# Separate lists of work for steps 1 to 3, 4 to 6 and each own tile of a recurrent layer

## The edit

The one list for steps 1 to 6 becomes two (`first_steps` and `history`), and the one for the own tiles becomes two (`own_front` for step 7, `own_step` for step 8). All lists, on TensorE, ScalarE, VectorE, GpSimd and the DMA queue, have their calls in another order. The first own tile's bonus and diagonal products move from the start of step 8 to the end of step 7, and the second's from the start of step 9 to the end of step 8. TensorE's calls for expert unit 6 are all in step 9, where lora, diff and down used to be in step 10; `down(7)` moves from behind the last chunk to the fifth of eight. Fillers on oW: from two in each of steps 2 to 6 and three in each of steps 7 and 8, to five in each of steps 2 and 3 and none after. The maths is unchanged. The core of a diff of some 1,900 lines:

```diff
+                miu(0)
+                if rec:
+                    keep_clock(1, w["oW"], DOWN)
                 if chain:
                     chain_p(2)
+                if rec:
+                    keep_clock(1, w["oW"], DOWN)
+                if chain:
                     from_values(3)
                     chain_sa(2)
+                if rec:
+                    inv_x(1)
+                    gram(2, False)
+                if chain:
                     chain_inc(2)
-                if rec:
-                    inv_x(1)
-                if front:
-                    miu(1)
+                miu(1)
                 if chain:
                     chain_p(3)
+                if rec:
+                    keep_clock(1, w["oW"], DOWN)
+                    keep_clock(1, w["oW"], DOWN)
...
+                if chain:
+                    chain_inc(7)
+
+            def history(step):
+                if step in UNITS:
+                    base(UNITS[step], 0)
                 chain_p(0)
-                keep_clock(1, w["oW"], ZB)
+                gram(0, False)
                 from_values(1)
                 chain_sa(0)
-                gram(0, rec_own)
-                if rec_own:
-                    gram_own(0)
-                mix(True)
-                keep_clock(1, w["oW"], ZB)
+                mix(False)
                 chain_inc(0)
+                gram(1, False)
+                chain_p(1)
+                from_values(2)
+                chain_sa(1)
                 miu(0)
-                gram(1, rec_own)
-                if rec_own:
-                    gram_own(1)
-                chain_p(1)
+                chain_inc(1)
...
@@ -909,149 +961,224 @@
                 keys_to_tokens(1)
                 ahead(from_values, 0)
                 chain_sa(7)
-                keep_clock(1, w["oW"], DOWN)
+                v_(0)
+                chain_inc(7)
+                bonus_()
+                diag()
+                own_g_B()
+                v_(1)
+
+            def own_step(step):
+                chain_p(0)
+                gram(0, True)
+                gram_own(0)
+                from_values(1)
+                mix(True)
+                chain_sa(0)
+                gram(1, True)
+                chain_inc(0)
+                gram_own(1)
+                miu(0)
+                chain_p(1)
+                miu(2)
+                inv_x(1)
+                from_values(2)
...
+                chain_p(6)
+                inv_off(4)
+                from_values(7)
+                keys_to_tokens(0)
+                keys_to_tokens(1)
+                chain_sa(6)
+                v_(1)
+                chain_inc(6)
+                bonus_()
+                chain_p(7)
+                ahead(from_values, 0)
+                chain_sa(7)
                 own_g_B()
                 chain_inc(7)
+                diag()
 
             def experts_step():
-                behind(diag)
-                behind(bonus_)
-                base(4, 0)
                 chain_p(0)
                 y_state(0)
+                base(4, 0)
                 from_values(1)
+                gram(0, True)
                 chain_sa(0)
                 chain_inc(0)
-                gram(0, True)
                 gram_own(0)
                 base(4, 1)
                 chain_p(1)
...
+                chain_inc(7)
                 y_values(7)
-                chain_inc(7)
+                y_after(4)
                 y_after(5)
-                base(6, 1)
                 y_after(6)
                 y_after(7)
...
-                o_(0, 0)
+                zt_(0, 1)
                 chain_p(6)
                 y_state(6)
                 y_values(4)
@@ -1059,19 +1186,16 @@
                 chain_sa(6)
                 y_values(5)
                 chain_inc(6)
-                zt_(0, 1)
+                o_(0, 1)
                 chain_p(7)
                 y_state(7)
+                chain_sa(7)
                 y_values(6)
                 y_after(4)
-                chain_sa(7)
                 y_values(7)
                 y_after(5)
                 y_after(6)
                 y_after(7)
-                o_(0, 1)
...
-                if steps["front_own"] >= 0:
-                    return own_front(step, steps["rec_own"] >= 0)
-                history(step, step <= TILES, step >= 2, step >= 3)
+                if step == FIRST_OWN + 2:
+                    return own_step(step)
+                if step == FIRST_OWN + 1:
+                    return own_front(step)
+                if step <= 3:
+                    return first_steps(step, step >= 2, step >= 3)
+                history(step)
 
...
                 new_state(3)
-                v8_(0, 1)
-                group_norm(0, 1)
+                hidden(7)
                 new_state(4)
                 centre(1, 0)
-                new_state(5)
                 o_read(0, 0)
                 v8_(1, 0)
-                hidden(7)
+                new_state(5)
+                group_norm(1, 0)
                 new_state(6)
-                group_norm(1, 0)
+                o_read(0, 1)
+                experts_out(1)
                 centre(1, 1)
-                o_read(0, 1)
                 v8_(1, 1)
-                experts_out(1)
                 group_norm(1, 1)
```

More of the change, by code:

```diff
@@ L684, in ahead, with first_steps @@
                 begin(now[0])
-            def history(step, front, rec, chain):
+            def first_steps(step, rec, chain):
                 if step == 1:
@@ L802, in history @@
                     chain_sa(6)
+                if step in LN_STEP:
+                    xt_(LN_STEP[step][-1])
                 if step in UNITS:
@@ new lines, in history @@
+                if step in UNITS:
+                    base(UNITS[step], 1)
+                chain_p(2)
+                gram(2, False)
+                inv_x(1)
+                from_values(3)
+                chain_sa(2)
+                if step in UNITS:
+                    lora(UNITS[step])
+                chain_inc(2)
+                miu(1)
+                chain_p(3)
+                gram(3, False)
+                from_values(4)
+                chain_sa(3)
+                kW(0)
+                kW(1)
@@ new lines, in history @@
+                chain_inc(3)
+                wk_A()
+                chain_p(4)
+                gram(4, False)
+                inv_off(1)
+                from_values(5)
+                chain_sa(4)
+                wk_B()
+                chain_inc(4)
+                inv_x(2)
+                chain_p(5)
+                a_B()
+                from_values(6)
+                chain_sa(5)
+                inv_off(2)
+                if step in UNITS:
+                    diff(UNITS[step])
+                chain_inc(5)
@@ L1309, in history @@
                     sa_out(3)
+                if step == 1:
+                    std(1)
+                if step == 2:
+                    exps(0)
                 if rec:
@@ L1386, in own_front @@
                 p_out(2)
+                sa_out(2)
+                p_out(3)
+                pack_gram(2)
+                sa_out(3)
+                if step in UNITS:
+                    relu(1, UNITS[step])
+                pack_gram(3)
+                ha()
+                p_out(4)
+                hwk()
+                sa_out(4)
+                sig_()
+                p_out(5)
+                kraw_()
+                sa_out(5)
+                agate_()
+                nrm_()
+                p_out(6)
@@ new lines, in history, with own_front @@
+                pack_gram(4)
+                keys_out(0)
+                sa_out(6)
+                if step in UNITS:
+                    relu(2, UNITS[step])
+                if step > 1 and step in STATS_STEP:
+                    std(STATS_STEP[step][0])
+                p_out(7)
+                sa_out(7)
+                rootd_()
+                ar0()
+                if step in LN_STEP:
+                    xnc_e(LN_STEP[step][-1])
+                v_e()
+                keys_out(1)
+            def own_front(step):
+                p_out(0)
+                mixt_e()
+                mixt_f()
+                sa_out(0)
+                pack_gram(0)
+                p_out(1)
+                pack_gram(1)
+                sa_out(1)
+                p_out(2)
+                sa_out(2)
+                pack_gram(2)
+                p_out(3)
+                sa_out(3)
+                ha()
+                p_out(4)
+                hwk()
+                pack_gram(3)
+                sa_out(4)
+                sig_()
+                kraw_()
+                p_out(5)
+                pack_gram(4)
+                agate_()
+                sa_out(5)
+                nrm_()
+                p_out(6)
+                sa_out(6)
+                rootd_()
+                hg()
+                r_e()
+                p_out(7)
+                sa_out(7)
+                ar0()
+                keys_out(1)
```

(228 more changed lines are left out.)

898 lines of the change are left out of this document (453 added, 445 removed).

## The program it belongs to

```python
# w, kk, v, k and a_gate come from mixed inputs through small matmuls ("front")
def step(S, inp):                      # 2048 times, one after the other, for each head
    rt, dt, kt, vt, at, bt = inp
    sa = jnp.einsum('bhij,bhj->bhi', S, at)
    S = S * dt[:, :, None, :] + sa[..., None] * bt[:, :, None, :] + vt[..., None] * kt[:, :, None, :]
    y = jnp.einsum('bhij,bhj->bhi', S, rt)
    return (S, y)
...
bonus = ((rh * kh * x_time).sum(-1, keepdims=True) * vh).reshape(Bn, Tn, Cn)
out = (y + bonus) * g @ oW.T
...
xn = _layernorm(x, axis=-1)
s = attn(xn)
g = _silu(ffn(xn))                     # top-2 of 8 experts, shared wi and wo, LoRA by expert
x = x + s * g
```

## Where the time went without the edit

| | before |
|---|---|
| median of 3 runs | 418.56 us (416.35 to 420.45) |
| the profiled execution's own time | 416.64 us |
| span of its slowest core, which the page shows | 414.8 us |
| TensorE (PE) busy | 356.9 us, 86% |
| VectorE (DVE) busy | 256.2 us, 62% |
| ScalarE (ACT) busy | 164.4 us, 40% |
| GpSimd (POOL) busy | 148.2 us, 36% |
| mean granted TensorE clock, slowest core | 0.903 |
| chain that ended last | PE 81%, issue 9%, DVE 6%, ACT 4% |
| filler matmuls on oW (L315), steps 2 to 8 | 32 passes of 379 ns at the median |

### Profiler output for the unedited kernel

How to read it: one execution, slowest core, us unless ns; L and a number is a source line. 1 busy time by engine, 2 the same in 40 slices (tenths; PEclk the granted TensorE clock), 3 DMA queues, 4 the chain that set the end, 5 groups by cost and what they waited for, 6 DMA issues and landing times.

```text
span 414.8 us, 21434 instructions; the slowest of 8 cores (409.3 to 414.8 us)
## 1 busy us (share of the span) xinstructions
PE 356.9 (86%) x9508; PEld 260.5 (63%) x9508; DVE 256.2 (62%) x599; ACT 164.4 (40%) x411; POOL 148.2 (36%) x184
## 2 busy tenths in 40 slices
PE   7687699799988998998889999978698687888994
PEld 5455467567666776776667667746476565665673
DVE  4647999857786776558454885947355242235364
ACT  3353547425633741554045326621254120213341
POOL 1203443632363276227422555314452224210311
PEclk9886989959999997999599999989988776998997
DMA  7960100112011111111110111011110111101101
GB/s 171 310 196 20 34 4 14 28 25 49 18 24 26 26 24 24 24 25 26 24 24 14 25 27 25 14 25 27 25 26 11 28 25 23 29 21 25 26 19 39
DMA packets 39564, 16.26 MB, mean 39 GB/s; under 512 B 35184, under 2 KB 37552, under 8 KB 39216
## 3 DMA queue, kind: packets, MB, share of 16 engines
q1 hardware_dynamic: 39040, 14.43, 14.0%
q10 hardware_dynamic: 432, 0.46, 0.4%
HBM read 7.52 MB, written 0.52 MB: 19 GB/s over the span
## 4 chain that ended last, share of the span: by engine, by line
PE 81%; issue 9%; DVE 6%; ACT 4%; ACTq 0%
PE ps L541 9%; PE ps L644 6%; PE ps L442 5%; PE ps L359 4%; PE ps L585 4%; PE ps L366 4%; PE ps L419 4%; PE ps L597 4%; PE ps L385 4%; PE ps L315 4%; PE ps L472 3%; PE ps L567 3%; PE ps L431 3%; PE ps L558 3%; PE ps L458 2%
## 5 line engine op out<-in xcount | busy, mean ns | idle before, releaser
L1536 POOL TENSOR_TENSOR bk<-bk,tot 128x512 f32<-128x512 f32 x40 | 53.2, 1329 | 56.0 <-PE ps L541 55.8
L1543 POOL TENSOR_TENSOR dec<-state,tot_chunk 128x128 f32<-128x128 f32 x63 | 31.7, 503 | 112.4 <-DVE state L1915 112.4
L1107 ACT ACTIVATE pp<-ps 128x64 f32<-128x64 f32 x64 | 14.2, 223 | 101.3 <-PE ps L585 101.3
L541 PE MATMUL ps<-bk,ar 64*32 64x32 f32 x3200 | 41.9, 203 | 13.9 <-issue 11.8
L1915 DVE TENSOR_TENSOR state<-dec,ps 128x128 f32<-128x128 f32 x63 | 17.9, 285 | 53.1 <-PE ps L644 52.4
L541 PEld LDWEIGHTS ps<-bk,ar 64*32 64x32 f32 x3200 | 36.4, 114 | 21.4 <-issue 15.7
L1860 DVE COPY_PREDICATED gq<-c_mask_g,ps 128x256 f32<-128x256 int32 (+1 forms) x40 | 25.8, 646 | 25.9 <-PE ps L541 25.6
L1104 ACT ACT_TABLE_LOAD x30 | 38.5, 1283 | 0.5
L1872 DVE TENSOR_TENSOR ar<-ar,tot 128x256 f32<-128x256 f32 (+1 forms) x40 | 31.0, 776 | 8.8 <-PE ps L541 8.8
L1738 DVE SCALAR_TENSOR_TENSOR mtmp<-ps,prm,dx 128x256 f32<-128x256 f32 x72 | 30.0, 474 | 7.4 <-PE ps L419 7.3
L1107 ACT ACTIVATE zs<-ps 128x64 f32<-128x64 f32 x64 | 14.2, 222 | 40.2 <-PE ps L610 40.1
(11 more groups left out here) (172 smaller groups left out, 804.2 us busy)
## 6 DMA issues: line engine op xcount, KB each, us to landing
bkt<-key_tokens SPq DMA_DIRECT2D x256, 16.0 KB, 1.9
zv<-v_tokens SPq DMA_DIRECT2D x128, 16.0 KB
x_in<-x SPq DMA_DIRECT2D x5, 256.0 KB, 3.6
w_wi<-w_wi_dram SPq DMA_DIRECT2D x1, 1024.0 KB, 8.4
w_wo<-w_wo_dram SPq DMA_DIRECT2D x1, 1024.0 KB, 11.6
x_own<-x SPq DMA_DIRECT2D x2, 256.0 KB, 7.0
w_lora_B<-w_lora_B_dram SPq DMA_DIRECT2D x1, 512.0 KB, 9.8
gate<-gate_tokens SPq DMA_DIRECT2D x32, 16.0 KB, 1.8
```

Of the source, the lines that this page charges most:

```text
L541: last = mm(packed(dst, 1 << l), a[half(h), q, g, h // 2, t], left(bk[half(h), :, g, h // 2, t], 1 << l), start=True, stop=True)
L1107: return nc.scalar.activation(dst, src, f, **scaling)
L1536: tt(v, v, d, ALU.mult).then_inc(S("bk_scaled"), 1)
L1543: tt(dec[:, :, :], state[:, :, :], tot_chunk[steps["chain"] % 2][:, g, :, j].unsqueeze(2).to_broadcast([128, 2, N]), ALU.mult).then_inc(S( ...
```

## Forecast, written ahead of the run

The prediction took TensorE to bound the kernel from step 2 on. Fillers, gaps and end at 3 us each made 9 us off 418.56 us: 409.5 us forecast, between 400 and 419, with 0.68 for faster by over 1%.

## On the chip

Run time went down by 4.0%.

The kernel after takes 401.11 us (median of 4 runs, 399.81 to 404.43) against 418.76 us before: a ratio of 0.9595, 95% interval 0.9537 to 0.9653, so 17.6 us less. That is faster, by about twice what was forecast. Ratios leave out executions in which the cores of one die ran slower at a lower clock; medians and ranges of times are of all executions.

What follows compares the result with a forecast made beforehand.

Steps and rivals of the forecast that it cites:

- The bound: Whole kernel from step 2 on: TensorE sets the time, busy 36.17 of 46.00 and 42.31 of 50.00 us in two steps.
- The gaps: Steps 8 and 9: 10.1 us of issue gaps stay; shorter ScalarE and VectorE waits in all later steps gain 3 us.
- The clock: Steps 4 to 8: without fillers the granted clock could fall to 0.82, costing 9.6 us with steps 8 and 9.
- Fillers: Twelve leave steps 4 to 8 (8.4 us), six enter steps 2 and 3 (4.2 us, partly idle time): 3 us net gained.
- The end: Kernel's tail: down(6) and down(7), 3.47 us of the chain, fall into earlier waits at a higher clock: 3 us gained.
- The price on record for the other side: Steps 4 to 9: waits open, clock falls, 9.6 us lost and fillers' 3 us gone: 422.1 us; slower given 0.13.

## Looking back

### Why the prediction was right in direction and half in size

**Main cause.** The largest part of the gain is TensorE's busy time: for nearly the same products it was busy for 339.9 us where it had been 354.9 us (medians of the cores), 15.0 of the 20.1 us by which the median core became shorter, as its mean granted clock rose from 0.91 to 0.94. Three steps from one kernel to the next divide the 17.6 us of the slowest core. The new lists without any filler in steps 2 to 8 took 409.97 us, 8 us less than the kernel before beside them (417.9 us). With their ten fillers of steps 2 and 3, and all later instructions at the same places in the stream, it was 405.95 us, another 4 us. The last 5 us, to 401.11 us, are position alone: the kernel of 405.95 us is the kernel after with 54 small unused matmuls in front, and with them its idle time that has no producer was 17.8 us, for 4.3 us without (the ratios of the two overlap a little, the median of the eight cores does not in any execution). No list and no forecast aimed at this position; these 5 us are luck as far as the record shows. That such stalls hang on position is shown more clearly without the fillers: 409.97 us (ratio 0.9803 to 0.9895) became 400.48 us (0.9486 to 0.9614) when ten small matmuls at the start took the place of the ten fillers. The clock does not hang on these stalls: with 17.8 us of them the mean clock was 0.942 to 0.952, with 4.3 us it was 0.940 to 0.946. So the first 8 us belong to the new order and to 32 filler passes less, and nearly all of that is busy time (342.9 us for 354.9 on the median core, with 57.2 us idle for 57.8); how they divide between the clock, the passes and shorter waits, and which list raises the clock, was not separated and stays open.

**The bound.** The forecast held TensorE for the bound of the kernel from step 2 on. That held in the main: it is busy for 87% of the span after, and the steps moved with its busy and idle time. But 40% of the chain that ended last is now the queue that issues the DMA copies, where TensorE had 81% before. ScalarE also makes six table loads less (30.8 us of them for 38.5), which the forecast had no term for; what they are worth was not tested.

**The gaps: the step that failed.** The forecast took the 10.1 us of idle time ahead of the Gram products in steps 8 and 9, "issue" with no producer, as something that stays, since "another order names no cause for them to go", and counted 3 us for shorter waits on ScalarE and VectorE. They went: 0.4 us is left there, and 18.6 us of the kind are gone in the whole kernel. In part others took their place: the keys' products now wait 9.0 us for the DMA copy of the keys in steps 8 and 9, as 16 gate copies, which take the queue 11.46 and 12.36 us to issue, now stand ahead of the last keys; so step 8 has as much idle time as before (8.9 for 8.7 us) and all idle time together fell by 5.9 us only. What the forecast had no cause for was the position of the instructions in the stream, on which these gaps hang. The waits on ScalarE and VectorE together did not get shorter (30.4 us before, 30.0 after): 5.4 us less on ScalarE, 5.0 us more on VectorE.

**The clock.** It was counted only as a danger. Taking late fillers away was to lower it; in the kernel after that did not come, its steps 4 to 6 run without fillers at 1.00. As a gain it was left out of the sum, and it is most of what the sum lacked: busy time fell by 15.0 us. The twelve passes less are an estimated 3 us of that, at 0.28 us each in a full queue, which leaves 12 us for a higher clock.

**Fillers.** They were counted for 3 us net gained, with those removed priced at 0.7 us each. Taking the twelve late ones out of the kernel before gave 419.85 us, ratio 1.0034 (0.9999 to 1.0068): nothing gained. The ten early ones keep step 3 at full clock (steps 2 and 3 together 67.6 us with them, 72.0 without, position alike); the kernel's time didn't show that at the final position, and at the worse one they were worth 4.0 us (405.95 for 409.97). So the early ones are a gain where the forecast had a cost, and the late ones no cost: the term was right on neither side.

**The end.** Counted for 3 us by moving the down products (3.47 us) forward; step 10 became 0.7 us shorter. The products left the tail, but a chain of 12.8 us stayed, as the group norm of the last half tile waits behind the experts' sums there too, and it is served at a clock of 0.78. The term was four times too large.

**The other parts.** With the own tiles' bonus and diagonal products put back to the next step the kernel took 401.21 us, as fast as with the change. The new lists alone, for steps 1 to 3, 4 to 6 and 7 to 10, saved 12.1, 2.4 and 8.1 us, which is more than the whole; each also moved the position of what came behind it, so these numbers don't rank the lists.

**The price on record for the other side** (422 us, from a falling clock in steps 4 to 8 without fillers) didn't come. In the old lists its mechanism is there and small: without the twelve late fillers the mean clock went from 0.91 to 0.90, and in steps 8 and 9 from 0.86 and 0.92 to 0.81 and 0.87, while the time went to 419.85 us, not told from the kernel before. In the new lists the clock of these steps rose without fillers, to 0.94 and 0.97.

### What to carry to other kernels

Idle time of TensorE with no producer, in the middle of a group of equal short matmuls, is a cost that can be moved: count the records between such gaps, and if the distances are multiples of one number, it matters which matmuls stand at those places. (To mix long matmuls between the short ones there would be a remedy; no run here tried it by itself.) Before a change in order, or a filler, is given credit for a few us, run the kernel once more with a handful of unused small instructions in front; here that alone moved a tuned kernel by 5 us. Look at the clock of the moved kernel too: here it stayed, so the stalls were not what it hung on. And parts of a reordering measured alone don't add up when each shifts all that follows.

### What the runs showed of the hardware that was not expected

TensorE's stalls come at multiples of some 125 matmul records, and they end with a packet of instructions. The instruction queue moves 75 packets of 16,384 bytes, 1.23 MB in all; TensorE has 2 x 9,496 matmul and weight-load records, 253 to each packet, and with 216 instructions more it moved 76 packets. The traces hold the time of each packet. In the kernel before 128 Gram records are cut after 86 of them:

```profile
296.26 0.95 PE L541 MATMUL ps<-bk,ar 64*32 64x32 f32 x86
299.78 0.62 PE L541 MATMUL ps<-bk,ar 64*32 64x32 f32 x42 [2.57 <-issue]
```

In this stall, from 297.21 to 299.78 us, one packet of instructions moved, from 297.33 to 298.35 us, and the matmuls went on 1.43 us after it. Over the eleven kernels that were profiled, all cores, 502 stalls with no producer were longer than 1 us behind the first 60 us, and 90% of them ended 1.22 to 1.60 us after such a packet had moved, where packets come every 5.3 us on average. The waits of more than 1 us for ScalarE, VectorE or a DMA show no such tie: 80% of them ended 0.6 to 3.7 us after a packet. So the stalls end as new instructions arrive; that is read from these times, and no run changed the loading itself. It fits the pace: 64 Gram records issue in 0.76 us, so 126 of them last an estimated 1.5 us, while a packet takes 1.0 us to move and the matmuls go on 1.4 us after it.

The Trainium skill, "Runtime: NRT & Kernel Launch", section "Instruction fetch mechanics", says that instructions come in blocks of 256 (16 KiB) and that crossing a block is mostly hidden. By the block size the trace agrees (16,384 bytes, 253 records and some waits to a packet); by the cost it doesn't where short matmuls are dense: single stalls were up to 2.57 us on the slowest core of the kernel before, and 22.9 us in all. The measurement decides.

A stall of 2.09 us was followed by 10 us at a granted clock of 0.53, near the lower of the two levels, 1.2 GHz. Stalls of 1.54 us at the same place were followed by such a fall on three cores and by none on another, and one of 1.81 us by none either. The length of the stall alone did not tell whether the clock fell.
